# Opening loads reordered, the experts' relayout moved behind the third unit's loads, four banks for two opening products, a split query product and five ring slots

**Profile.** One profiled execution on the slowest core, in us unless ns is written; L12 is line 12 of the kernel. 1 busy time (PEld: TensorE's weight loads), 2 busy tenths in 40 slices (PEclk: granted clock), 3 DMA queues, 4 the chain that ended last, 5 costly groups with the idle time before them and its releaser, 6 DMA issues. The chain is left out here.

```text
span 3387.1 us, 20370 instructions
## 1 busy us (share of the span) xinstructions
PE 2446.5 (72%) x6316; PEld 1167.2 (34%) x6316; DVE 2505.5 (74%) x1928; ACT 1237.5 (37%) x1970; POOL 1049.0 (31%) x291
## 2 busy tenths in 40 slices
PE   4775121589788864699787865699788867979875
PEld 1232000234344432334433432344434433444432
DVE  2986989899699988996988979966989922121023
ACT  3433232443534534344425454324434322021122
POOL 0233544434245353332344433412353410000000
PEclk8775555699889976799889986799799977979986
DMA  2163000111226630122126630122136611215730
GB/s 85 33 194 109 0 6 0 31 59 55 69 74 207 212 106 6 50 64 69 50 97 202 201 104 0 51 71 72 40 121 208 205 55 50 69 46 192 252 112 13
DMA packets 151196, 307.87 MB, mean 91 GB/s; under 512 B 29808, under 2 KB 47216, under 8 KB 150000
## 3 DMA queue, kind: packets, MB, share of 16 engines
q1 hardware_dynamic: 130864, 261.41, 24.8%
q10 hardware_dynamic: 15104, 28.38, 2.4%
q0 software_dynamic: 5120, 16.78, 1.5%
HBM read 278.21 MB, written 43.78 MB: 95 GB/s over the span
## 5 line engine op out<-in xcount | busy, mean ns | idle before, releaser
L1664 POOL TENSOR_TENSOR ya<-ya,hb 128x2048 f32<-128x2048 f32 x188 | 859.8, 4574 | 1375.7 <-DVE hb L1386 1295.7
L1386 DVE TENSOR_TENSOR_SCAN hb<-da,hb 128x2048 f32<-128x2048 f32 x192 | 866.1, 4511 | 1.3
L1007 ACT ACTIVATE da<-dl,pk 128x511 f32<-128x511 f32 x768 | 489.3, 710 | 562.2 <-DVE hb L1386 545.5
L1303 DVE TENSOR_TENSOR hb<-du,ps 128x2048 f32<-128x2048 f32 x192 | 435.7, 2269 | 28.8 <-PE ps L675 17.2
L1394 DVE TENSOR_TENSOR hb<-hb,ps 128x2048 f32<-128x2048 f32 x192 | 437.4, 2278 | 0.6
L675 PE MATMUL ps<-bct,sel 64*128 64x512 f32 x192 | 112.2, 584 | 332.1 <-DVE hb L1303 327.1
L704 PE MATMUL ps<-V,ring 128*128 128x512 f32 x512 | 246.0, 634 | 23.7 <-DVE ucv L1284 13.0
L665 PE MATMUL ps<-ring,hid 128*128 128x512 f32 x544 | 242.5, 600 | 3.2 <-ACT X L1172 1.6
L854 PE MATMUL ps<-ring,hid 128*128 128x352 f32 x480 | 199.6, 499 | 48.7 <-DMA ring<-egu 40.5
L858 PE MATMUL ps<-ring,hid 128*128 128x352 f32 x480 | 193.0, 485 | 12.3 <-ACT X L1172 11.9
L675 PEld LDWEIGHTS ps<-bct,sel 64*128 64x128 f32 x192 | 40.8, 213 | 459.4 <-DVE hb L1303 369.7
(11 more groups left out here) (242 smaller groups left out, 3439.6 us busy)
## 6 DMA issues: line engine op xcount, KB each, us to landing
ring<-egu SPq DMA_DIRECT2D x240, 352.0 KB, 3.4
ring<-in_w_edn SPq DMA_DIRECT2D x72, 512.0 KB, 4.9
ring<-in_w_fgu SPq DMA_DIRECT2D x44, 512.0 KB, 3.6
ring<-in_w_in SPq DMA_DIRECT2D x32, 512.0 KB, 3.6
hid<-xrows SPq DMA_DIRECT2D x60, 256.0 KB, 3.5
yrows<-X ACTq DMA_DIRECT2D x60, 256.0 KB, 4.2
ring<-in_w_egu SPq DMA_DIRECT2D x24, 512.0 KB, 3.3
ring<-in_w_edn SPq DMA_DIRECT2D x60, 192.0 KB, 4.4
```

The costliest lines, as they stand in the source:

```text
L1007: i = act.activation(dav(n % 2)[:, k, 1:], dl[:, k, 1:], ACT.Exp, scale=Aneg[:, (4 * (u % 3 - 1) if u % 3 else UC) + k, m:m + 1])
L1303: dve.tensor_tensor(hbv(m % NHB), du[:, :, :], wide(ps[:, 5, :], 4), ALU.mult).then_inc(s["dbu"], 1)
L1386: dve.tensor_tensor_scan(hb[:, h, :], da[:, b % 2, :], hb[:, h, :], 0.0, ALU.mult, ALU.add)\
L1664: pool.tensor_tensor(sums, ya[:, :, :], hbv(m % NHB), ALU.add).then_inc(s["acc"], 1)
```

**Timings so far.**

| what | value |
|---|---|
| time before, median of 3 runs (lowest to highest) | 3390.8 us (3381.3 to 3396.3) |
| the profiled execution, its own time and its span | 3388.9 us, 3387.1 us |
| VectorE busy | 2505.5 us (74%) |
| TensorE matmuls busy | 2446.5 us (72%) |
| ScalarE, GpSimd busy | 1237.5 us, 1049.0 us |
| mean granted TensorE clock | 0.825 |
| DMA share from 235 to 260 us | 1.03 (299 GB/s) |
| DMA share from 345 to 600 us | 0.00 to 0.01 (0 to 3 GB/s) |

**Task.**

```python
# layer 0: x 1024 channels, 16 states
proj = rmsnorm(x) @ w_in.T;  u, gate = split(proj)
u = silu(causal_conv1d(u));  t, B, C = split(u @ w_x.T)
dt = softplus(rmsnorm(t) @ w_dt.T + b_dt)
h[t] = exp(dt*A) * h[t-1] + dt*B*u;   y = sum_n(h*C) + u*D
x = x + (y * silu(gate)) @ w_out.T;   x = layernorm(x_in + x + swiglu(x))
# the same kind of scan over the context: 512 channels, 16 states
u = silu(conv(x_in_w @ ctx));  dt, B, C from x_proj_w @ u and dt_proj_w
x = layernorm(x + scan(u, dt, B, C) * silu(x))
# 8 experts, 2 a token, plus shared experts
x = layernorm(x + routed_experts(x) + shared_swiglu(x))
# layer 1: attention in segments of 4, whose weights the kernel folds first
x = layernorm(x + segment_attention(x))
q, k = Wq @ ctx + bq, Wk @ ctx + bk
x = layernorm(x + softmax(q.T @ k) applied to x)
x = layernorm(x + router_top8_bias(x))
```

**Patch.** The first context and the first hidden rows are loaded ahead of the residual rows; the bias table of the last router moves from the head of the queue to just ahead of the relayout, with a signal of its own. The relayout of all eight experts is issued after the weight load of scan unit 2. The first sequence's context product and the first unit's step-size product use banks 0 to 3 in place of one bank. The query and key products become two tasks, and the ring gets a fifth slot. Since the plan's entries and `NSLOT` change, every engine's order is worked out anew.

```diff
-NSLOT, SLOT = 4, 1024
+NSLOT, SLOT = 5, 1024
...
-            after = [(("dt_mm", q, k - 1), "act")] if k else [last, ready, ...]
+            after = [(("dt_mm", q, k - 1), "act" if q else "pe")] if k else [last, ready, ...]
...
-            put(60, ("c_mm", b, n), "pe", 1.8, (("c_ev", b, n - 1), "dve") if n else (("c_load", b, 0), "act", 4),
+            put(60, ("c_mm", b, n), "pe", 1.8, (("c_ev", b, n - 1), "dve") if n and b else (("c_load", b, 0), "act", 4), (("c_mm", b, n - 1), "pe") if n else None,
...
-        chain(60, ("att_qk", b, 0), [("pe", 5), ("act", 1.4)], (("t_load", b, 0), "act", 4),
-              (("p_gz", b + 1, 2 * UC - 1), "dve") if b + 1 < SEQS else None)
-        row = (("att_qk", b, 0), "act")
+        row = chain(60, ("att_qk", b, 0), [("pe", 1.9), ("act", 0.75)], (("t_load", b, 0), "act", 4),
+                    (("p_gz", b + 1, 2 * UC - 1), "dve") if b + 1 < SEQS else None)
+        row = chain(60, ("att_qk", b, 1), [("pe", 1.9), ("act", 0.75)], row)
...
                     n.append((w_dt[:, 512 * a:512 * a + 512] if a >= 0 else x_dt_w, s["h_dtm"], 4 * b + 4))
+                    if b == 2:
+                        n += [("relay", e, 0) for e in range(EXP)]
...
                     n.append((w_qo[i], s["folded"], i + 1))
-                    if i % 2:
-                        n.append(("relay", i // 2, 0))
...
-                sp.dma_start(eb[:, :], ebias).then_inc(s["pk_in"], 16)
...
                         if e == 0:
+                            sp.dma_start(eb[:, :], ebias).then_inc(s["eb_in"], 16)
                             sp.dma_start(xrows, edn[0:NBLK * P, :]).then_inc(s["relay"], 16)
...
-                        else:
+                        elif b:
                             pe.wait_ge(*of("h_conv", b, n))
...
-                            i = pe.matmul(ps[:, 6, :], cur["c"][:, o:o + P], cx(b)[:, k, :],
+                            i = pe.matmul(ps[:, 6 if b else n, :], cur["c"][:, o:o + P], cx(b)[:, k, :],
...
-                        else:
+                        elif q:
                             pe.wait_ge(s["dt_abs"], 4 * q + n)
...
-                        pe.matmul(ps[:, 5, :], cur["d"][0:rows, n * P:(n + 1) * P], low[0:rows, :],
+                        pe.matmul(ps[:, 5 if q else n, :], cur["d"][0:rows, n * P:(n + 1) * P], low[0:rows, :],
...
-                act.dma_start(X[:, :, :], xT[0]).then_inc(s["x_in"], 16)
+                act.dma_start(cx(0), ctxT[0]).then_inc(s["ctx_in"], 16)
+                act.dma_start(hx[:, :, :], xT[0]).then_inc(s["hx_in"], 16)
...
-                act.wait_ge(s["pk_in"], 32)
+                act.wait_ge(s["pk_in"], 16)
...
+                    if b == 0 and t in ("hx_load", "c_load"):
+                        if t == "hx_load":
+                            act.dma_start(X[:, :, :], xT[0]).then_inc(s["x_in"], 16)
```

More of the change, by code:

```diff
@@ L103, in plan @@
         for k in range(4):
-            after = [(("dt_mm", q, k - 1), "act")] if k else [last, ready, (("sa", first - 2, 0), "act") if q else None]
+            after = [(("dt_mm", q, k - 1), "act" if q else "pe")] if k else [last, ready, (("sa", first - 2, 0), "act") if q else None]
             chain(15, ("dt_mm", q, k), [("pe", 0.9), ("act", 1.45)], *after)
@@ L300, in lender @@
         return t, b, 1
+    if t == "att_qk" and n == 0:
+        return t, b, 1
     if t in ("dt_mm", "c_mm") and n == 0:
@@ L306, in lender @@
         return t, b, min(n + 1, span(t, n)[1] - 1)
-    return task if t in ("c_bc", "fold", "att_qk", "bg", "bd") else None
+    return task if t in ("c_bc", "fold", "bg", "bd") else None
 def schedule():
@@ L353 @@
 SIGNALS = (
-    [f"slot{i}" for i in range(NSLOT)] + ["pk_in", "memz", "pm_in", "aneg", "set"] +
+    [f"slot{i}" for i in range(NSLOT)] + ["pk_in", "eb_in", "memz", "pm_in", "aneg", "set"] +
     ["x_in", "hx_in", "ctx_in", "tctx_in", "out_done"] +
@@ L574, in loads @@
                         n.append((src,) + of("down", b, 4 if t == "ffn_down" else 8))
-                elif t == "att_qk":
+                elif t == "att_qk" and i == 0:
                     n.append((w_qk,) + of("qk", b, 2))
@@ L920, in _ @@
                     elif t == "att_qk":
[L921 to L934, removed]
+                        if n == 0:
+                            cur["qk"] = slot()
+                            pe.wait_ge(*of("tctx_in", b, 16))
+                            if b + 1 < SEQS:
+                                pe.wait_ge(*of("h_gz", b + 1, UC))
+                            if b + 2 < SEQS:
+                                pe.wait_ge(*of("h_bc", b + 2, 2))
+                        else:
+                            pe.wait_ge(*of("qk_sb", b, 1))
+                        for k in range(CC):
+                            o = (n * CC + k) * P
+                            i = pe.matmul(ps[:, 6, :], cur["qk"][:, o:o + P], tcx[:, k, :],
+                                          start=(k == 0), stop=(k == CC - 1))
+                        i.then_inc(s["qk"], 1)
                     elif t == "att_row":
@@ L984, in _ @@
                         pe.wait_ge(*of("wt", b, 1))
+                        pe.wait_ge(s["eb_in"], 16)
                         for e in range(TT):
@@ L1023, in _ @@
                 for t, b, n in order["act"]:
[L1024 to L1027, removed]
+                    if b == 0 and t in ("hx_load", "c_load"):
+                        if t == "hx_load":
+                            act.dma_start(X[:, :, :], xT[0]).then_inc(s["x_in"], 16)
+                    elif t == "hx_load":
+                        act.wait_ge(*of("resid", b - 1, 1))
+                        act.wait_ge(*of("xn", b - 1, KC))
                         act.dma_start(hx[:, :, :], xT[b]).then_inc(s["hx_in"], 16)
@@ L1031, in _ @@
                             act.wait_ge(*of("h_mm", b - 1, 20))
-                        elif b:
+                        else:
                             act.wait_ge(*of("h_mm", b - 1, 4))
@@ L1064, in _ @@
                                 act.wait_ge(*of("g2", b - 2, TT))
-                            dst, bank, w, bias = yb(b)[:, n, :], 6, "conv_wB", "conv_bB"
+                            dst, bank, w, bias = yb(b)[:, n, :], 6 if b else n, "conv_wB", "conv_bB"
                         act.activation(dst, ps[:, bank, :], ACT.Identity, bias=c(bias, n),
@@ L1101, in _ @@
                         act.wait_ge(s["h_dtm"], 4 * q + n + 1)
-                        act.activation(dl[:, n, :], ps[:, 5, :], ACT.Relu, bias=bias)
-                        act.activation(hbv(1)[:, n, :], ps[:, 5, :], ACT.Abs, bias=bias).then_inc(s["dt_abs"], 1)
+                        bank = 5 if q else n
+                        act.activation(dl[:, n, :], ps[:, bank, :], ACT.Relu, bias=bias)
+                        act.activation(hbv(1)[:, n, :], ps[:, bank, :], ACT.Abs, bias=bias).then_inc(s["dt_abs"], 1)
                     elif t == "skip":
@@ L1199, in _ @@
                     elif t == "att_qk":
-                        for g, (dst, bias) in enumerate(((qT, "bq"), (kT, "bk"))):
-                            act.wait_ge(*of("qk", b, g + 1))
-                            act.activation(dst, ps[:, 6, :], ACT.Identity, bias=c(bias)).then_inc(s["qk_sb"], 1)
+                        dst, bias = ((qT, "bq"), (kT, "bk"))[n]
+                        act.wait_ge(*of("qk", b, n + 1))
+                        act.activation(dst, ps[:, 6, :], ACT.Identity, bias=c(bias)).then_inc(s["qk_sb"], 1)
                     elif t == "att_row":
@@ L1303, in dbu @@
                     dve.tensor_tensor(hbv(m % NHB), du[:, :, :], wide(ps[:, 5, :], 4), ALU.mult).then_inc(s["dbu"], 1)
-                dve.wait_ge(s["pk_in"], 32)
+                dve.wait_ge(s["pk_in"], 16)
                 dve.wait_ge(s["aneg"], 2)
@@ L1335, in _ @@
                     elif t == "c_ev":
-                        conv(b, n, n, 6, yb(b)[:, n, :], "conv_wB")
+                        conv(b, n, n, 6 if b else n, yb(b)[:, n, :], "conv_wB")
                     elif t == "p_th":
```

**Outcome.** New time over old: 0.9836, so faster.

The changed kernel takes 3333.28 us (median of 4 runs, 3327.18 to 3338.49) against 3388.46 us for the kernel before, timed beside it: a ratio of 0.9836, with a 95% interval of 0.9807 to 0.9865, or 55 us less. The profiled execution's span went from 3387.1 to 3333.7 us, 53.4 us less.

What follows compares the result with a forecast made beforehand. Until about 600 us VectorE's successive selective scans were taken as the bound, so time saved there counts at the end. Terms 20 + 4 + 14 + 8 = 46 us gave 3345 us, range 3303 to 3382 us.

Steps and rivals of the forecast that it cites:

- the first context product: Opening: context loaded first and four banks end the four convolutions near 32 us instead of 52.9 us, 20 us gained.
- four banks in the first step-size product: Opening, first scan unit: four accumulator banks for this product may give 4 us more.
- the moved relayout: Attention-weight folds: the experts' copy, moved behind the third unit's loads, no longer delays folded weights and VectorE; 14 us.
- the fifth ring slot: Routed expert blocks: shorter waits for expert weights, 40.5 us in four sequences, of which 8 us gained.
- a microsecond gained on VectorE before 600 us is kept: Scans until about 600 us: the first mixer result waits for the third, so VectorE time lost there is lost at the end.
- about a quarter: Expert-weight waits of 40.5 us: only the last of four sequences is not hidden behind a scan; 8 us taken.
- the half clock that the prediction named: Folds: they still run at half clock, so 14 us were counted, not every VectorE gap.
- The prediction's way to a slower kernel: Unit changes: replanned order doubles VectorE's 78.5 us wait, ending near 3423 us; chance of slower by over 0.5%: 0.08.
- The split query product is worth little: Query and key products made two tasks: little gain claimed, no term in the sum.

**Why the prediction was right, and where it was not.**

The forecast was 3345 us, 46 us less than the kernel before, as a sum of four terms: 20 for the first context product, 4 for four banks in the first step-size product, 14 for the moved relayout, 8 for the fifth ring slot. The kernel took 3333.28 us, 55 us less. The main cause is a pair: the opening with its loads reordered and four banks, worth 28 us by itself (3361.62 against 3389.95 us), and the fifth ring slot, worth 30 us by itself (3359.87 us).

**The opening: right in mechanism and size.** The prediction said that the first context product waits for its context, that one bank makes matmul, eviction and convolution alternate, and that the convolutions would end near 32 us. They end at 32.2 us. Scan unit 0 subtracts its step size, which marks where a unit begins, 24.8 us sooner, where 24 were predicted. That a microsecond gained on VectorE before 600 us is kept held for the opening as a whole: unit 3 begins 29.8 us sooner, at 619 us, and the opening alone has 26.0 of its first 29.6 us left at unit 1 and 29.4 at the last stores. It did not hold for each part: with four banks alone 19.6 us at unit 0 became 14.9 at unit 1 in the profiled execution. By the timed runs four banks alone brought 20 us and the load order alone some 10.

**The fifth slot: mechanism right, term mis-sized.** The step that failed is "about a quarter" of TensorE's 40.5 us of waits for expert weights, taken as 8 us. The waits were not spread evenly over the four sequences: 23.9 of the 40.5 us lay in the last one, the only one not hidden behind a scan. And that count holds only what matmuls themselves waited; the window of the stage would have shown 29.0 us of idle TensorE in 162, of which 21.4 went. The term also left out the folds, where the slot alone cut TensorE's waits for weights from 12.7 to 3.9 us. Across all runs the stretch from the first expert rows to the last routed down product takes 156.3 to 162.6 us with four slots and 133.7 to 136.9 us with five. A block has six weight loads; with four slots the chain waits for a load of gate weights and one of down weights in turn, 11.3 us a block, and with five it is mostly loads of down weights, 8.8 us. The Trainium skill (Trainium Kernel Development and Optimization, Best Practices) asks to overlap transfers with compute by double buffering. The trace agrees, and shows that the depth counted: the overlap was there with four slots, with TensorE busy for 133.0 of 162.0 us and the DMA engines for a share of 0.76.

**The relayout: term too large, because it was priced apart from the ring.** 14 us were taken for the copy leaving the folds' loads alone. The stretch between the first two units became 5.1 us shorter (233.3 to 228.2 us), and with the copy put back into the changed kernel it took 3338.73 us, some 4 us more and not told from none. What the copy cost the folds is TensorE's wait for their weights: 12.7 us in the kernel before, and 12.3 to 16.1 us in all runs with four slots and the copy in its old place. Moving the copy alone left 2.1 us of it, and that kernel was some 10 us faster. But the fifth slot alone, with the copy in its old place, left 3.9 us, and the changed kernel with the copy put back had 5.4 us, against 2.3 with the move. So the fifth slot had already taken most of the wait that the move was to save, and the two terms could not simply be added; the waits show this, the timed 10 and 4 us lie too near each other to do so. VectorE's first large gap of 9.1 us tells the same: it is 1.5 us after the change, but no more than 4.1 us with the copy put back. What stays is the half clock that the prediction named: without the copy TensorE is busy for 20.00 of 20 us at a granted 0.50, and the scan's row broadcast still comes 2.9 us late. Also, 2.7 us of normalisation on VectorE moved from the opening into this stretch.

**The new order of all engines: not the danger named, but a small loss unseen.** The prediction's way to a slower kernel was that VectorE's waits at unit changes, 78.5 us, might double. They fell to 54.6 us in the matching stretch. The gain swings with the new order, from 29.8 us at unit 3 to 44.1 at unit 4 and 24.6 at unit 8, and the kernel with the copy put back, in the same order, swings likewise (25.3, 39.8 and 23.7); what it loses behind unit 4 was not followed up. "The split query product is worth little" missed something: from the end of the last routed down product to the last stores the changed kernel takes 8.0 us more, 137.6 against 129.6 us. TensorE's timeline of before shows the first attention row (L940) ahead of the shared experts' down products (L665), and the token mixing (L968) from 3323.00 us (of the mixing the rows below show only the part up to 3330 us before and 3270 us after):

```profile
3242.04 1.98 PE L932 MATMUL ps<-V,ring 128*128 128x512 f32 x4 [0.78 <-ACT T L1202]
3243.86 2.74 PE L873 MATMUL ps<-ring,X 128*128 128x512 f32 x6
3246.44 1.02 PE L940 MATMUL ps<-T 128*128 128x512 f32 x2
3247.30 20.86 PE L665 MATMUL ps<-ring,hid 128*128 128x512 f32 x48
...
3323.00 7.53 PE L968 MATMUL ps<-V,X 128*128 128x512 f32 x17 [1.79 <-ACT V L1211]
```

and after:

```profile
3182.53 2.74 PE L875 MATMUL ps<-ring,X 128*128 128x512 f32 x6
3185.11 1.88 PE L934 MATMUL ps<-V,ring 128*128 128x512 f32 x4
3186.83 20.76 PE L667 MATMUL ps<-ring,hid 128*128 128x512 f32 x48
...
3207.43 1.02 PE L942 MATMUL ps<-T 128*128 128x512 f32 x2
...
3262.54 1.12 PE L942 MATMUL ps<-T 128*128 128x512 f32 x2 [1.71 <-ACT V L1218]
...
3267.87 2.90 PE L970 MATMUL ps<-V,X 128*128 128x512 f32 x3 [0.78 <-ACT V L1218]
```

The first row now comes behind the 20.8 us of down products, each later row moves back with it, and the fourth, at 3262.54 us, sits on the chain just ahead of the mixing. Of the 8.0 us, 5.2 lie there (11.7 us in place of 6.4 from the transposes behind the layer normalisation to the mixing); 0.9 is the key product (the L934 row), now behind the last down product; 1.7 are the mixing itself, 15.7 us at a granted clock of 0.89 against 14.0 us at 1.00. The changed kernel with the relayout put back, which has the same order, has this tail too (138.0 us); the fifth slot alone and the opening alone do not (128.8 and 129.4 us). Whether the split query or the plan's fifth slot brings this order was not run apart.

With that the sum comes out near: 28 for the opening, 30 for the slot, about 4 for the relayout, less 8 at the end, is 54 us of the 55 measured. That it is so near is partly chance: the 28 and the 30 are known to some 7 us each (22 to 36 and 24 to 38), and the swing between units 3 and 8 is not in it. The prediction too was near partly by luck, because its terms erred in opposite ways: the slot by 20 us and more and the opening by 4 too little, the relayout by about 10 too much, and the 8 us lost at the end were not in it.

**What to carry to other kernels.**

Price a deeper ring from the idle time of the one stage in which its loads are not hidden (here 29.0 of 162 us, of which 21.4 went), not from a share of a total over the whole run; the waits gather where nothing covers them. Do not add the gains of two changes that shorten the same wait: moving the copy cut TensorE's waits for the folds' weights from 12.7 to 2.1 us with four slots, but only from 5.4 to 2.3 with five. One accumulator bank shared by a product's chunks costs the full round through every engine, here 24.4 us for four convolutions against 12.2 with four banks and the loads as before. When a change lets a planner lay the order anew, look at the tail of the last stage: small independent tasks that used to fill gaps can end up on the chain, as an attention row did here, for 5 of the 8 us lost.

**What the runs showed of the hardware.**

The granted clock in the opening differed between kernels whose tasks are in the same order there, and so did its length: from 60 to 80 us it was 0.83 in the kernel before, 0.54 with the fifth slot alone and 0.60 with the relayout moved alone, and unit 0 subtracted its step size at 83.11, 91.01 and 89.23 us. What set the clock there is not shown. Unit 1 began at 316.43, 316.33 and 315.46 us, but that does not show that the folds make up for a late opening: TensorE's wait for their weights was 12.7 us in the first kernel and 3.9 and 2.1 us in the other two. One profile of such an opening tells its length to some 8 us only, which is why the halves of the opening are judged by the timed runs.

At the folds TensorE was granted 0.50, that is 1.2 GHz, from 240 to 260 us, while its records fill 20.00 of 20 us; in the last routed blocks it was granted 1.00 with 134.32 of 142 us. The busy time alone did not show which level to reckon with; the column of the granted clock did.
